# Convolution bias rows prepared inside attention, four staging buffers for x stores, eight tiles' statistics inside the spiking layer

**Profile.** The page is one execution under the profiler, slowest core; times in us unless marked ns, Lnnn a source line. Parts: engine busy times, 40 slices in busy tenths (PEclk is TensorE's granted clock), DMA queues, the critical chain, the costliest instruction groups (busy, mean ns, idle before and its releaser), DMA issues.

```text
span 4325.7 us, 58437 instructions; the slowest of 8 cores (4245.8 to 4325.7 us)
## 1 busy us (share of the span) xinstructions
PE 3397.6 (79%) x20402; PEld 1677.3 (39%) x20402; DVE 1657.0 (38%) x2104; ACT 1564.2 (36%) x2803; POOL 739.0 (17%) x745
## 2 busy tenths in 40 slices
PE   1399999999995577765556778655479989999989
PEld 1133333344443334433333444333234445555534
DVE  3155556535446200029981000489722011111134
ACT  2188888430213322335553223455500013232310
POOL 4600100010102221223330111233210000000011
PEclk9899999999997788987778889777789999999989
DMA  3896620044443564632234554122275555666554
GB/s 109 134 156 77 76 35 11 1 71 77 68 78 90 125 108 102 118 91 72 61 76 75 97 112 99 62 74 59 62 146 154 152 186 219 221 244 242 197 174 137
DMA packets 292488, 480.97 MB, mean 111 GB/s; under 512 B 86000, under 2 KB 187888, under 8 KB 281840
## 3 DMA queue, kind: packets, MB, share of 16 engines
q0 software_dynamic: 80208, 267.05, 30.4%
q1 hardware_dynamic: 212000, 210.18, 16.3%
HBM read 493.82 MB, written 173.80 MB: 154 GB/s over the span
## 4 chain that ended last, share of the span: by engine, by line
PE 64%; DMA 12%; ACT 7%; DVE 6%; issue 6%; DVEq 1%; POOLq 1%; POOL 1%; another core or an unknown queue 1%; ACTq 0%; SPq 0%
PE pair L1855 7%; PE pair L610 5%; PE pair L1063 5%; PE pair L1694 5%; PE pair L622 5%; PE pair L1051 5%; DMA xs<-xs_stage 4%; PE pair L429 4%; PE pair L390 4%; PE pair L415 3%; ACT L L1377 3%; PE pair L1887 3%; PE pair L1869 3%; DVE yn L1455 3%; PE pair L1679 2%
## 5 line engine op out<-in xcount | busy, mean ns | idle before, releaser
L547 ACT ACTIVATE Ebuf<-pair 128x1024 bf16<-128x1024 f32 x512 | 514.7, 1031 | 210.9 <-PE pair L417 210.5
L1855 PE MATMUL pair<-xgT,wset 128*128 128x384 bf16 x2304 | 390.5, 329 | 16.3 <-DVE geT L1980 15.1
L1063 PE MATMUL pair<-xna,wxb 128*128 128x512 bf16 x1152 | 281.7, 405 | 96.7 <-ACT raw L1163 94.1
L429 PE MATMUL pair<-Ebuf,vnat 128*128 128x512 bf16 x1024 | 305.7, 379 | 2.7 <-DVE cev L495 1.0
L1377 ACT ACTIVATE L<-pair,lbias 128x128 bf16<-128x128 f32 x1024 | 279.4, 382 | 41.3 <-PE pair L1295 39.8
L1855 PEld LDWEIGHTS pair<-xgT,wset 128*128 128x128 bf16 x2304 | 224.3, 98 | 165.9 <-issue 20.2
L1980 DVE TENSOR_TENSOR geT<-silu,pair 128x384 bf16<-128x384 bf16 x144 | 78.4, 554 | 533.8 <-ACT silu L1940 268.3
L1051 PE MATMUL pair<-wzb,xna 128*128 128x512 bf16 x1024 | 251.6, 391 | 22.0 <-DMA wzb<-wz 21.5
L610 PE MATMUL pair<-xna,wfcb 128*128 128x512 bf16 x1024 | 230.8, 390 | 7.8 <-DMA wfcb<-wfc 5.6
L1306 PE MATMUL pair<-id,yn 128*128 128x128 bf16 x512 | 65.3, 271 | 216.6 <-DVE yn L1455 201.6
L390 PE MATMUL pair<-xna,wqb 128*128 128x512 bf16 x512 | 177.1, 391 | 69.2 <-DMA wqb<-wqkv 58.2
(11 more groups left out here) (240 smaller groups left out, 5575.2 us busy)
## 6 DMA issues: line engine op xcount, KB each, us to landing
web<-we POOLq DMA_DIRECT2D x192, 256.0 KB, 29.0
wfcb<-wfc POOLq DMA_DIRECT2D x64, 256.0 KB, 3.5
wpjb<-wproj POOLq DMA_DIRECT2D x16, 1024.0 KB, 9.7
zs<-zst SPq DMA_DIRECT2D x128, 128.0 KB, 2.0
xs<-xs_stage SPq DMA_DIRECT2D x64, 256.0 KB, 7.1
xsb<-xs SPq DMA_DIRECT2D x32, 512.0 KB, 3.9
zsb<-zs SPq DMA_DIRECT2D x32, 512.0 KB, 4.9
ydram<-yT SPq DMA_DIRECT2D x32, 512.0 KB, 3.9
```

The source lines that it names most:

```text
L429: i = pe.matmul(bank[:], vnat[p % 2][:, lo:lo + 128], Ebuf[g % 4][:, par * 512:(par + 1) * 512], start=(kt == 0), stop=(kt == NTT - 1))
L547: a.activation(Ebuf[g % 4][:], SC[g % 2][:], AF.Exp, bias=-12.0, scale=0.125).then_inc(a_exp, 1)
L1063: h = pe.matmul(IP[m % 2][:], wxb[t % 4][:, c * 128:(c + 1) * 128], xnb[c][:, q * 512:(q + 1) * 512], start=(c == 0), stop=(c == NCH - 1))
L1855: i = pe.matmul(bank[:, 0:TS], ws_[w][:, at:at + 128], xgT[j % 2][:, dc * TS:(dc + 1) * TS], start=(dc == 0), stop=(dc == NCH - 1))
```

**Timings so far.**

| what | us |
|---|---|
| time, median of 3 (range) | 4302.85 (4278.18 to 4303.85) |
| profiled execution: its own time, span of its slowest core | 4327.24, 4325.7 |
| spans of cores 0 to 3 | 4310.8, 4325.7, 4297.1, 4283.1 |
| spans of cores 4 to 7 | 4261.2, 4245.8, 4269.2, 4254.3 |
| busy TensorE, VectorE, ScalarE, GpSimd | 3397.6, 1657.0, 1564.2, 739.0 |
| chain that ended last: TensorE, DMA, ScalarE, VectorE | 64%, 12%, 7%, 6% |
| chain: stores `xs<-xs_stage` | 4% |
| first round of `cb_pool`: its load issued at | 1.61 |
| first weight load of attention issued at, its matmuls from | 127.85, 139.51 |
| 16 copies `web<-we` issued from, weights of pair 1 wanted from, next matmul of the chain | 128.40, 173.98, 202.27 |
| second layer norm: statistics of one of its 16 tiles (VectorE) | 1.43 |

**Task.**

```
xn = layernorm(x)
x = x + attn(xn, Wq, bq, Wk, bk, Wv, bv, Wo, bo) + spiking_ffn(xn, W_fc, W_proj)
# spiking_ffn: y = square(relu(xn @ W_fc.T)) @ W_proj.T; five leaky steps with a threshold;
# mean of the spikes
xn = layernorm(x)
x = x + bimamba(xn, ...) + moe(xn, ...)
# bimamba: rmsnorm, then for each direction z, xBC, dt = xn @ W_in.T;
# causal convolution of width 4 with bias and silu on xBC; A = -exp(A_log); scan; gate; W_out
```

**Modification.** Four things. `cb_pool` leaves stage 1 and runs on GpSimd in the attention, for p = 1, between the issue of the second weight load and the additions of the output bias to `X`; its two tiles lie in the space of `wo_h0`, which is loaded at p = 6. ScalarE doesn't wait for the constants any more before the layer norm: the exponentials of the Mamba parameters move to the start of the spiking layer. The last spike counts of the spiking layer's first half are added in the first step of its second half, and the statistics of tiles 0 to 7 for the second layer norm are taken in the second half's steps 1, 3, ... 15. The staging buffers for x are four instead of two, in another region of SBUF; their semaphores are those of the x loads, which start at 64.

```diff
     def init_act(a):
         a.wait_ge(c_ms, 1)
-        a.wait_ge(c_ld, 16 * N_CONST)
-        for d in range(2):
-            i = a.activation(dpar_sb[d][:, 32:64], dpar_sb[d][:, 32:64], AF.Exp)
-        i.then_inc(c_al, 1)
...
-    R = Region(LIMIT - 3200, LIMIT)
-    cb32 = R.tile("cb32", [96, 512], F32)
-    cb16 = R.tile("cb16", [96, 512], BF16)
...
+    wo_at = (R.at + 63) // 64 * 64
     wo_h0 = R.tile("wo_h0", [128, 8 * 512], BF16)
     woh = [wo_h0, qk6[0]]
+    R_cb = Region(wo_at, wo_at + 8 * 512 * 2)
+    cb32 = R_cb.tile("cb32", [96, 512], F32)
+    cb16 = R_cb.tile("cb16", [96, 512], BF16)
...
             g.dma_start(wqb[p % 2][:], wqkv[p]).then_inc(a_w[p % 2], 16)
             if p == 1:
+                cb_pool(g)
                 for t in range(NTT):
                     g.tensor_tensor(X[t][:], X[t][:], bor[:], ALU.add).then_inc(a_bo, 1)
...
@@ ffn_pe
+                if half and fc == 0:
+                    count_back(15)
...
-                    if 2 * m + th:
+                    if (2 * m + th) % 16:
                         count_back(2 * m + th - 1)
...
@@ ffn_dve
+                if half and fc == 0:
+                    add_counts(15)
+                if half and fc % 2 and fc < 16:
+                    ln_stats_dve(v, fc // 2)
...
-                    if n:
+                    if n % 16:
                         add_counts(n - 1)
...
     def ffn_act(a):
+        for d in range(2):
+            a.activation(dpar_sb[d][:, 32:64], dpar_sb[d][:, 32:64], AF.Exp)
...
     def ln1_dve(v):
-        for t in range(NTT):
+        for t in range(NTT // 2, NTT):
             i = ln_stats_dve(v, t)
...
-    stg = [OV.tile(f"xs_stage_{i}", [128, 4 * 256], BF16) for i in range(2)]
+    stg = [R.tile(f"xs_stage_{i}", [128, 4 * 256], BF16) for i in range(4)]
...
-    s_xst = [S(f"s_xst{i}") for i in range(2)]
+    s_xst, XST0 = x_ld, 64
...
@@ p_silu_act
                     w = n // 2 - 4
-                    if t % 2 == 0 and d * 32 + w >= 2:
-                        a.wait_ge(s_xst[w % 2], 16 * (d * 16 + w // 2))
-                    a.activation(bass.AP(stg[w % 2], (t % 2) * 128,
+                    if t % 2 == 0 and d * 32 + w >= 4:
+                        a.wait_ge(s_xst[w % 4], XST0 + 16 * (d * 8 + w // 4))
+                    a.activation(bass.AP(stg[w % 4], (t % 2) * 128,
...
@@ p_store_sp
-                             bass.AP(stg[w % 2], 0, [[4 * 256, 128], [256, 4], [1, 256]])
-                             ).then_inc(s_xst[w % 2], 16)
+                             bass.AP(stg[w % 4], 0, [[4 * 256, 128], [256, 4], [1, 256]])
+                             ).then_inc(s_xst[w % 4], 16)
...
@@ the gpsimd block
         def _(g):
-            cb_pool(g)
             fence(g, "pool", 1)
             attn_pool(g)
```

More of the change, by code:

```diff
@@ L212, in fence @@
                 eng.wait_ge(sem, stage)
-    c_ms, c_id, c_ld, c_al = S("c_memset"), S("c_ident"), S("c_load"), S("c_alog")
+    c_ms, c_id, c_ld = S("c_memset"), S("c_ident"), S("c_load")
     x_ld = [S(f"x_load{t}") for t in range(4)]
@@ L241, in init_act @@
         a.wait_ge(c_ms, 1)
-        a.wait_ge(c_ld, 16 * N_CONST)
-        for d in range(2):
-            i = a.activation(dpar_sb[d][:, 32:64], dpar_sb[d][:, 32:64], AF.Exp)
-        i.then_inc(c_al, 1)
-    cb_ld, cb_st = S("cb_load"), S("cb_store")
-    R = Region(LIMIT - 3200, LIMIT)
-    cb32 = R.tile("cb32", [96, 512], F32)
-    cb16 = R.tile("cb16", [96, 512], BF16)
[L253 to L256, removed]
-                if n:
[L258 to L275, removed]
     R = top.rest()
@@ L370, in cast_pool, with cb_pool @@
             g.dma_start(dst, src).then_inc(c_cast, 16)
+    cb_ld, cb_st = S("cb_load"), S("cb_store")
+    def cb_pool(g):
+        for d in range(2):
+            for q in range(4):
+                n = d * 4 + q
+                if n:
+                    g.wait_ge(cb_st, 16 * n)
+                g.dma_start(cb32[:], bass.AP(convrow[d].tensor, q * 512, [[0, 96], [1, 512]])
+                            ).then_inc(cb_ld, 16)
+                g.wait_ge(cb_ld, 16 * (n + 1))
+                g.tensor_copy(cb16[:], cb32[:])
+                g.drain()
+                for lo in (32, 64):
+                    g.tensor_sub(cb32[lo:lo + 32, :], cb32[lo:lo + 32, :], cb16[lo:lo + 32, :])
+                g.drain()
+                for lo in (32, 64):
+                    g.tensor_copy(cb16[lo:lo + 32, :], cb32[lo:lo + 32, :])
+                g.drain()
+                g.tensor_sub(cb32[64:96, :], cb32[64:96, :], cb16[64:96, :])
+                g.drain()
+                g.tensor_copy(cb16[64:96, :], cb32[64:96, :])
+                g.drain()
+                g.dma_start(cb_dram[d][:, q * 512:(q + 1) * 512], cb16[:]).then_inc(cb_st, 16)
+        g.wait_ge(cb_st, 16 * 8)
     def step_at(g):
@@ L1185, in p_stored_sp @@
             sp.wait_ge(s_zst[r], 16 * ((64 * (d + 1) + 2 - r) // 3))
-        for r in range(2):
-            sp.wait_ge(s_xst[r], 16 * 16 * (d + 1))
+        for r in range(4):
+            sp.wait_ge(s_xst[r], XST0 + 16 * 8 * (d + 1))
     def p_start_dve(v, d):
```

**Forecast.** Four stages with different limits: fence on GpSimd's rounds, attention on its weight-load queue, projections on ScalarE's store waits, layer norm on statistics. 4303 - 72 + 137 - 140 - 11 = 4217, put at 4220 us, range 4150 to 4290.

**After the run.** Change in run time: -2.6%.

The changed kernel takes 4188.0 us (median of 4, 4173.04 to 4394.55) against 4303.35 us (4278.18 to 4376.16) beside it. The ratio is 0.974, with a 95% interval of 0.9691 to 0.9789. In some executions the cores of one die, or of both, show a lower granted clock and take some per cent longer; the ratios leave these out, and so do the times given for the experiments, except where they are called those of all. The profiled execution took 4173.04 us, its slowest core, core 1, 4171.5 us.

The account below looks back on a forecast made before the run.

Parts of the forecast that it names:

- four terms of the sum: Whole kernel: start -72, attention stall +137, store waits -140, layer norm statistics -11 us, from 4303 to 4217.
- the wait in attention: TensorE before head pair 2: weights wanted at 152, landing at about 290 us, a new stall of about 137 us.
- The gain in the projections: State space layer's projection: four buffers save 140 us of ScalarE's 188.1 us of waits for x staging stores.
- the size of what goes to z stores: State space layer's projection: what remains of 188.1 us beyond the 140 kept turns into z store waits, same queue.
- first bias load landed: GpSimd's queue in attention: the second load, ahead of the rounds, lands about 74 us after the stage starts.
- rounds done: GpSimd's queue in attention: seven and a half quiet rounds of 14 us from 74 give 180 us.
- additions: GpSimd's queue in attention, behind the rounds: the additions take 37 us more.
- The weights were wanted: Attention: TensorE wants pair 2's weights at 152 us, when pair 0 ends.
- the draining of the 16 copies: GpSimd's queue ahead of pair 2's weights: next 16 copies take 8 us to issue, about 72 to drain.
- The start: Before attention: layer norm starts at about 16, takes 39 us, the fence opens at about 55; removes 72 us.
- Eight tiles' statistics: Start of the next layer norm: eight tiles at 1.43 us each leave it, 11 us, hidden under matmuls.

**Why the prediction was right, and which terms were off.**

The prediction was 4220 us, range 4150 to 4290, faster by over 1% with a chance of 0.75. Measured were 4188.0 us against 4303.35 us. All four terms of the sum had the right sign and cause. The one that was mis-sized on every core is the wait in attention, forecast at 137 us: it was 117.4 us long on the slowest core, and attention grew by 105 to 122 us on the eight. The gain in the projections was forecast at 140 us and was 27 us larger on the slowest cores, but 142 us in the mean of cores 4 to 7.

**The main cause: ScalarE no longer waits in the Mamba projections for the stores of its staging buffers.** Forecast were 140 us of the 188.1 us. With four staging buffers the waits for these stores are 0 us, those for z stores rose from 15.7 us to 41.8 us, and the two projection stretches are 166.8 us shorter (886.4 to 719.6 us), on the slowest core of each execution. The kernel before with the four buffers alone took 4138 to 4149 us; the changed kernel with two buffers took 4324 us in the median, slower than the kernel before by about 1%. The step that was off is the size of what goes to z stores: 48 us were set aside, 26.1 us were lost.

These are the numbers of core 1, the slowest. In the mean of the eight cores the kernel before waited 163.8 us for the x stores, not 188.1, the z waits rose by 17.6 us (12.9 to 30.5), and the projections shrank by 147 us (859 to 712 us). In the mean of cores 4 to 7, whose granted clock was 0.901 before and 0.900 after, they shrank by 142 us (852 to 710 us); from the changed kernel with two buffers to that with four it is 141 us in the mean of all eight (852 to 712 us). So the 140 us were near the mark in part by luck: against the mean they start some 24 us too high and set some 30 us too many aside.

The time per store didn't change (7.1 us median to landing before, 6.9 us after), only how far back the buffer looks. The code offers a reason why two were too few: SyncE issues the x stores of a step only behind its four z stores, so that the last of five convolutions can need a buffer whose store isn't issued yet. That order was read, not tried.

A second thing helped that the forecast hadn't. TensorE's granted clock over these stretches rose from 0.90 and 0.89 to 0.96 and 0.98, between levels of 1.2 and 2.4 GHz, and its busy time for the same matmuls fell from 691.0 to 662.9 us. Its x projection matmuls took 405 ns in the mean before and 386 ns after, and 405 ns again in the changed kernel with two buffers, so this too comes with the number of buffers. Before, the chain of waits stood up to 19.5 us at a time behind these stores. How much of these 28 us is in the 166.8 us, beside the waits themselves (188.1 - 26.1 = 162.0 us), can't be told apart, as the two overlap. The Trainium skill, "TensorE: Matmul & The Clock Gate", Part 1, says that an idle array falls to half rate and a busy one returns to full; these windows agree, and so does the stall in attention, where the granted clock was 0.52 from 202 to 320 us.

**The price: TensorE waits 117.4 us for the weights of head pair 2.** Forecast were 137 us. Moved into the queue of pair 1, the eight serial rounds stand ahead of the 16 additions, the next 16 copies and this load. Counted from the stage's start, forecast against measured: first bias load landed at 74, 71.7; rounds done at 180, 182.0; additions 37, 36.77; from the first of the 16 copies to the landing of the load 72, 47.7; in all 290, 266.5. (The prediction names 8 us of issuing beside the 72 us; added up like that its terms make 297. Its 290 comes out only with the issuing inside the 72 us, and so they are compared here.) The weights were wanted at 152, and at 149.1. One term failed, the draining of the 16 copies, by 24 us. The 72 us are what the kernel before took at the start of attention, from its first copy at 128.40 to the landing of the second weight load, 63.7 us after its issue at 136.55. There the stage's other transfers ran beside the copies; in the stall there was next to nothing else. The windows of these stretches, before from 128 us and after from 202 us, as length, busy us of TensorE matmul, weight load, VectorE, ScalarE and GpSimd, granted clock, DMA share and GB/s:

```profile
128.00:280.00 152.00, 102.76 (x644) 40.92 (x644) 51.23 (x45) 66.09 (x65) 64.30 (x70) 0.91 1.07 161
```

```profile
202.00:320.00 118.00, 0.90 (x6) 0.17 (x4) 0.69 (x1) 2.00 (x2) 81.10 (x91) 0.52 0.42 49
```

The DMA share was 1.07 at 161 GB/s in the first and 0.42 at 49 GB/s in the second. That the copies are faster alone is read from these two windows; it wasn't tried by itself.

Two runs settle the cause. With the eight bias rounds spread, two for each of four head pairs, attention fell from 863.9 to 747.6 us and the kernel to 4060.14 us: the wait is a matter of the order in one queue, not of contention. With the copies of pair 1 issued behind the load, the load landed 10.0 us after its issue instead of 39.4, and the wait was 81.4 us: some 81 us are the rounds, the additions and the load itself, 36 us the copies. The Trainium skill, "DMA: Bandwidth & Descriptors", section "Queues, rings and completion order", says that each DMA engine takes turns between the queues it has work for, and, where it speaks of the queues of SyncE and ScalarE, that descriptors are consumed in ring order on each DMA engine. The trace of GpSimd's queue fits the same order: the small bias load issued at 63.24 us, behind 16 copies and a weight load, landed some 62 us later, and the seven behind it, each issued once the store before it had landed, in about 3 us each. The turns between queues no run here shows.

**The start: 72 us forecast, 74.0 us measured** (first weight load at 127.85 before, 53.80 after). ScalarE begins at 14.62 us, and the layer norm lasts about 38 us from there. The share of the two edits wasn't measured separately. The kernel before ended its layer norm at about 82.5 us, and its fence opened about 45 us later; so by an estimate from these times 45 us are due to the rounds and the other 29 us to the wait for the constants.

**Eight tiles' statistics: 11 us forecast.** From the last projection matmuls of the spiking layer to Mamba's first, the kernel before took 113.3 us and the changed one 101.9 us, 11.4 us less for 8 times 1.43 us. Inside the spiking layer they cost nothing: it was 5.0 us shorter, with the mean of its up projection matmuls at 383 instead of 390 ns, and 382 ns also where the spiking layer was untouched. That part is no gain of the change; nor are the 8.9 us at the end, whose code is the same.

**The sum.** -74.0 + 117.1 - 172.0 - 16.4 - 8.9 = -154.2 us on the slowest core of the profiled executions; by the medians it is 115 us. The profiled execution of the kernel before (4327.24 us) lies 24 us above its median, that of the changed one (4173.04 us) 15 us below. In the former, cores 0 to 3, with the slowest core among them, took 4303.9 us in the median, and cores 4 to 7 took 4257.7 us. The mean of cores 4 to 7 in both executions gives a sum nearer to the medians: start -71.7, attention +113.9, spiking layer to routing -11.9, Mamba -136.9, the end +0.7, in all -105.9 us. Against the forecast terms -72, +137, -11 and -140 (together -86 us) only the one for attention is then off, by 23 us.

**What to carry to other kernels.**

Work that leaves a stage's end isn't gone: write down what stands behind it in its new queue, and when that is wanted. Here eight serial rounds that ended 182 us into the stage, with 37 us of additions and 16 copies behind them, stood ahead of a weight load and cost 117 us, and two rounds at a time in the same engine's idle stretches cost nothing (4188.0 to 4060.14 us). When an engine waits for stores, look at how many stores it looks back and when they are issued, before at their speed: here the median landing stayed at 7 us, and twice the buffers took the waits for these stores from 188.1 us to nothing.

**What was not expected of the hardware.**

- Removing waits on ScalarE made TensorE's own work cheaper: the mean of the x projection matmuls fell from 405 to 386 ns, and the granted clock rose from 0.90 to 0.96. With two buffers in the changed kernel the mean was 405 ns again.
- A bias load of 192 KB, if alone in its queue, came in about 3 us, and behind copies and a weight load in about 62 or 79 us. How long it took in these runs was told by what its queue held, not by its size.
